# Last mixture stage: layer-norm statistics one group earlier, gates split before they are transposed, expert bias folded into the shared expert's product

### What is the reference?

```python
def _layernorm(x, axis=-1, eps=1e-05):
    m = jnp.mean(x, axis=axis, keepdims=True)
    v = jnp.var(x, axis=axis, keepdims=True)
    return (x - m) / jnp.sqrt(v + eps)

def _L1_ffn_ref(x, gate_W, W1, b1, W2, b2, Ws1, bs1, Ws2, bs2, route_scale):
    B, S, D, E, H, K = (4, 256, 128, 8, 64, 2)
    scores = jax.nn.sigmoid(x @ gate_W) * route_scale
    topk_scores, topk_idx = jax.lax.top_k(scores, K)
    topk_w = topk_scores / topk_scores.sum(-1, keepdims=True)
    onehot = jax.nn.one_hot(topk_idx, E, dtype=x.dtype)
    gate_full = jnp.einsum('bsk,bske->bse', topk_w, onehot)
    h = jax.nn.gelu(jnp.einsum('bsd,edh->bseh', x, W1) + b1, approximate=False)
    y = jnp.einsum('bseh,ehd->bsed', h, W2) + b2
    expert_out = jnp.einsum('bse,bsed->bsd', gate_full, y)
    shared = jax.nn.gelu(x @ Ws1 + bs1, approximate=False) @ Ws2 + bs2
    return expert_out + shared
...
    x = x + _L1_ffn_ref(_layernorm(x, axis=-1), ...)
    return x
```

### What was edited?

All of it lies in the last stage. The layer norm takes its mean and variance with DVE's aggregate instruction and its inverse root with a power on GpSimd (POOL); statistics of group g + 3 are taken in step g, so the root of a group is asked for one step before DVE normalises the group. The gates are rounded on DVE and put, high and low part side by side, in a tile of 32 columns for each sequence, so that one transpose brings both parts out as 16 rows (of 32), one ACT copy makes the operand of the spread, and one product with a doubled spread matrix takes the place of two. The shared expert's hidden units move to rows 64 to 127 of their chunk; ACT copies the transposed gates into rows 0 to 31 of that chunk, and the second weights of the shared expert hold b2 twice in rows 0 to 15, so that the separate bias product is left out. The low part of x and the split of the first weights move from DVE to POOL. On PE, ACT, DVE and POOL the loop over groups now has four groups ahead of it in straight code, not two.

```diff
--- before.py
+++ after.py
@@ -1440,10 +1440,10 @@
 
 def last_experts(nc, ps, s, NG, X, D, K, out):
 
-
     E, H = D.E, D.H
     C = E * H // P
     HW = (C + 1) * P
+    GR, SHARED = slice(0, 32), slice(P - H, P)
     with ExitStack() as ctx:
         def sb(name, shape, dt):
             return ctx.enter_context(nc.sbuf_tensor("last_" + name, shape, dt))
@@ -1455,17 +1455,19 @@
         HT = sb("HT", [P, 2, C + 1, GT], F32)
         HG = sb("HG", [P, 2, C, GT], F32)
 
-        GTr, GH, GL = sb("GTr", [P, 2, GT], F32), sb("GH", [P, 2, GT], F32R), sb("GL", [P, 2, GT], F32R)
+        GF = sb("GF", [P, 2, GT], F32R)
         SR = sb("SR", [P, C * P], F32R)
+        GH, GS = sb("GH", [P, GB, E], F32R), sb("GS", [P, GB, 32], F32)
         G = sb("G", [P, GB, E], F32)
         Ex, E1, Sg, Sc, SS = (sb(x, [P, GB, E], F32) for x in ("Ex", "E1", "Sg", "Sc", "SS"))
         sm, rsm = sb("sm", [P, GB], F32), sb("rsm", [P, GB], F32)
         XB = sb("XB", [P, 2, GB, P], F32)
         O = sb("O", [P, 2, GB, P], F32)
-        tl, T = ln_tiles(sb, "t"), select_tiles(sb, E)
-        def after_next(g):
-
-            return not isinstance(g, int) or g + 2 < NG
+        tl, T = short_norm_tiles(sb, "t"), select_tiles(sb, E)
+
+        def within(g, ahead):
+
+            return not isinstance(g, int) or g + ahead < NG
 
         HB, GP, YB, TP, RB = ps[:, 0:3, :], ps[:, 3:5, :], ps[:, 5, :], ps[:, 6, :], ps[:, 7, :]
         block = ctx.enter_context(nc.Block())
@@ -1503,7 +1505,9 @@
                 for c in range(C + 1):
                     k = (C + 1) * g + c
                     f = slice(c * P, (c + 1) * P)
-                    pe.wait_ge(s.w_split, 3)
+                    if c == 0:
+                        pe.wait_ge(s.w_split, 2)
+                        pe.wait_ge(s.xl_ready, g + 1)
                     before = (2, 2, C + 1, 3, 3)[c]
                     if some(k - before + 1):
                         pe.wait_ge(s.gelu_done, k - before + 1)
@@ -1515,19 +1519,19 @@
 
             def transpose_gates(g):
                 pe.wait_ge(s.gate_ready, g + 1)
+                pe.wait_ge(s.ex_ready, g + 1)
                 for b in range(GB):
-                    ins = pe.transpose(RB[0:E, b * P:(b + 1) * P], G[:, b, :], K.ident)
+                    ins = pe.transpose(RB[GR, b * P:(b + 1) * P], GS[:, b, :], K.ident)
                 ins.then_inc(s.g_transposed, 1)
 
             def spread_gates(g, par):
 
-                pe.wait_ge(s.gl_ready, g + 1)
+                pe.wait_ge(s.gt_ready, g + 1)
                 for c in range(C):
                     if some(C * g + c - 1):
                         pe.wait_ge(s.gated, C * g + c - 1)
-                    pe.matmul(GP[:, c % 2, :], SR[:, c * P:(c + 1) * P], GH[:, par, :], start=True, stop=False)
-                    pe.matmul(GP[:, c % 2, :], SR[:, c * P:(c + 1) * P], GL[:, par, :],
-                              start=False, stop=True).then_inc(s.g_spread, 1)
+                    pe.matmul(GP[:, c % 2, :], SR[GR, c * P:(c + 1) * P], GF[GR, par, :],
+                              start=True, stop=True).then_inc(s.g_spread, 1)
 
             def down(g, par, half):
                 if half == 0:
@@ -1539,8 +1543,7 @@
                     t = slice(b * P, (b + 1) * P)
                     for c in range(C):
                         pe.matmul(YB[:, t], HG[:, par, c, t], D.w2[:, c, :], start=c == 0, stop=False)
-                    pe.matmul(YB[:, t], HT[:, par, C, t], D.ws2, start=False, stop=False)
-                    ins = pe.matmul(YB[:, t], GTr[:, par, t], D.b2, start=False, stop=True)
+                    ins = pe.matmul(YB[:, t], HT[:, par, C, t], D.ws2, start=False, stop=True)
                 if half == 1:
                     ins.then_inc(s.y_done, 1)
 
@@ -1555,15 +1558,15 @@
                 spread_gates(g, par)
                 if not last:
                     up(g + 1, 1 - par)
-                if after_next(g):
+                if within(g, 2):
                     start(g + 2, par)
                 down(g, par, 0)
                 if not last:
                     transpose_gates(g + 1)
                 down(g, par, 1)
-                if after_next(g):
+                if within(g, 2):
                     router(g + 2, par)
-            over_groups(pe, NG, body)
+            over_groups(pe, NG, body, 4)
 
         @block.scalar
         def _(act):
@@ -1593,7 +1596,8 @@
                         if some(g - 1):
                             act.wait_ge(s.y_done, g - 1)
                     bank = c % 3
-                    act.activation(HT[:, par, c, :], HB[:, bank, :], ACT.Gelu, bias=D.b1[:, c:c + 1])\
+                    rows = slice(0, P) if c < C else SHARED
+                    act.activation(HT[rows, par, c, :], HB[rows, bank, :], ACT.Gelu, bias=D.b1[rows, c:c + 1])\
                        .then_inc(s.gelu_done, 1)
 
             def gates(g, par):
@@ -1602,42 +1606,37 @@
                     act.wait_ge(s.y_done, g - 1)
                 if some(C * (g - 1)):
                     act.wait_ge(s.g_spread, C * (g - 1))
-                act.activation(GTr[0:E, par, :], RB[0:E, :], ACT.Copy)
-                act.activation(GH[0:E, par, :], RB[0:E, :], ACT.Copy).then_inc(s.gt_ready, 1)
+                act.activation(GF[GR, par, :], RB[GR, :], ACT.Copy)
+                act.activation(HT[GR, par, C, :], RB[GR, :], ACT.Copy).then_inc(s.gt_ready, 1)
 
             high(0, 0)
             expo(0)
             high(1, 1)
             gelu(0, 0)
-            act.wait_ge(s.w_split, 3)
+            act.wait_ge(s.ht_cleared, 1)
             gates(0, 0)
             expo(1)
 
             def body(g, par, first, last):
                 if not last:
                     gelu(g + 1, 1 - par)
-                if after_next(g):
+                if within(g, 2):
                     high(g + 2, par)
                 if not last:
                     gates(g + 1, 1 - par)
-                if after_next(g):
+                if within(g, 2):
                     expo(g + 2)
-            over_groups(act, NG, body)
+            over_groups(act, NG, body, 4)
 
         @block.vector
         def _(dve):
-            def norm(g, par):
-                def free():
-                    if some(g - 1):
-                        dve.wait_ge(s.x_transposed, g - 1)
-                ln_vector(dve, s.ln, g, lambda b: seq(X, g, b), lambda b: XS[:, par, b:b + 1, :], tl, free)
-
-            def low(g, par):
-                dve.wait_ge(s.xh_ready, g + 1)
-                if some((C + 1) * (g - 1)):
-                    dve.wait_ge(s.h_done, (C + 1) * (g - 1))
-                dve.tensor_tensor(XL[:, par, :], XF[:, par, :], XH[:, par, :].bitcast(F32), ALU.subtract)\
-                   .then_inc(s.xl_ready, 1)
+            def statistics(g):
+                ln_stats(dve, s.ln, lambda b: seq(X, g, b), tl)
+
+            def normalise(g, par):
+                if some(g - 1):
+                    dve.wait_ge(s.x_transposed, g - 1)
+                short_apply(dve, s.ln, g, lambda b: seq(X, g, b), lambda b: XS[:, par, b:b + 1, :], tl)
 
             def gates(g):
 
@@ -1658,14 +1657,13 @@
                 if some(g):
                     dve.wait_ge(s.g_transposed, g)
                 dve.tensor_tensor(G[:, :, :], SS[:, :, :], rsm[:, :].unsqueeze(2).to_broadcast([P, GB, E]),
-                                  ALU.mult).then_inc(s.gate_ready, 1)
-
-            def split_gates(g, par):
-                dve.wait_ge(s.gt_ready, g + 1)
-                if some(C * (g - 1)):
-                    dve.wait_ge(s.g_spread, C * (g - 1))
-                dve.tensor_tensor(GL[0:E, par, :], GTr[0:E, par, :], GH[0:E, par, :].bitcast(F32), ALU.subtract)\
-                   .then_inc(s.gl_ready, 1)
+                                  ALU.mult).then_inc(s.gate_made, 1)
+                dve.wait_ge(s.gate_made, g + 1)
+                dve.tensor_copy(GH[:, :, :], G[:, :, :]).then_inc(s.gate_high, 1)
+                dve.wait_ge(s.gate_high, g + 1)
+                dve.tensor_copy(GS[:, :, 0:E], GH[:, :, :].bitcast(F32))
+                dve.tensor_tensor(GS[:, :, E:2 * E], G[:, :, :], GH[:, :, :].bitcast(F32), ALU.subtract)\
+                   .then_inc(s.gate_ready, 1)
 
             def apply(g, par):
                 for c in range(C):
@@ -1686,45 +1684,70 @@
                 dve.tensor_tensor(O[:, par, :, :], YB.rearrange("p (b d) -> p b d", b=GB),
                                   XB[:, par, :, :], ALU.add).then_inc(s.o_ready, 1)
 
-            norm(0, 0)
-
-            dve.memset(GTr[:, :, :].rearrange("p a t -> p (a t)"), 0.0).then_inc(s.w_high, 1)
-            dve.wait_ge(s.w_high, 1)
-            dve.tensor_copy(GH[:, :, :], GTr[:, :, :])
-            dve.tensor_copy(GL[:, :, :], GTr[:, :, :]).then_inc(s.w_split, 1)
-            dve.tensor_copy(SR[:, :], D.spread).then_inc(s.w_split, 1)
-            dve.tensor_copy(WH[:, :], D.w1).then_inc(s.w_high, 1)
-            dve.wait_ge(s.w_high, 2)
```

(84 more changed lines are left out.)

### Where does the old version spend its time?

One profiled execution on the slowest core, in us unless ns is written; L12 is line 12 of the kernel. 1 busy time (PEld: TensorE's weight loads), 2 busy tenths in 40 slices (PEclk: granted clock), 3 DMA queues, 4 the chain that ended last, 5 costly groups with the idle time before them and its releaser, 6 DMA issues. The chain is left out here.

```text
span 1765.7 us, 42746 instructions
## 1 busy us (share of the span) xinstructions
PE 1630.7 (92%) x16282; PEld 1345.6 (76%) x16282; DVE 985.4 (56%) x3364; ACT 889.4 (50%) x1358; POOL 676.4 (38%) x847
## 2 busy tenths in 40 slices
PE   6999989999659999999999999999999889995878
PEld 4767756666448988999999999999999756664666
DVE  4667645666766756435345354444454266666675
ACT  4767647676314344443444434444444377773543
POOL 3334343454444442454442644434535333221000
PEclk8999979999769999999999999999999999997999
DMA  5000000000020000010000100000000000000000
GB/s 162 3 3 3 3 13 14 8 8 2 1 84 1 1 1 0 1 55 1 1 0 1 66 1 1 1 1 1 1 1 0 7 14 14 7 1 1 13 13 24
DMA packets 18711, 23.58 MB, mean 13 GB/s; under 512 B 1648, under 2 KB 15472, under 8 KB 17520
## 3 DMA queue, kind: packets, MB, share of 16 engines
q1 hardware_dynamic: 18544, 21.28, 3.7%
HBM read 19.18 MB, written 2.10 MB: 12 GB/s over the span
## 5 line engine op out<-in xcount | busy, mean ns | idle before, releaser
L1237 ACT ACTIVATE moe_HT<-ps,moe_B 128x512 f32<-128x512 f32 x512 | 340.5, 691 | 371.8 <-PE ps L1154 371.0
L1167 PEld LDWEIGHTS ps<-moe_W,moe_HT 128*128 128x128 f32 x4096 | 476.9, 192 | 15.3 <-DVE moe_ACC L1332 5.8
L1167 PE MATMUL ps<-moe_W,moe_HT 128*128 128x128 f32 x4096 | 478.3, 275 | 4.3 <-DVE moe_ACC L1332 4.3
L1332 DVE SCALAR_TENSOR_TENSOR moe_ACC<-ps,moe_G,moe_ACC 128x128 f32<-128x128 f32 x384 | 107.8, 343 | 329.9 <-POOL moe_ACC L1413 200.1
L1152 PE MATMUL ps<-moe_XH,moe_WH 128*128 128x512 f32 x512 | 215.4, 421 | 0.0
L1403 POOL TENSOR_TENSOR moe_ACC<-Y,moe_SG 128x512 f32<-128x512 f32 x32 | 33.3, 1040 | 460.0 <-DVE moe_SG L1320 447.7
L1153 PE MATMUL ps<-moe_XH,moe_WL 128*128 128x512 f32 x512 | 203.2, 397 | 0.0
L1154 PE MATMUL ps<-moe_XL,moe_WH 128*128 128x512 f32 x512 | 202.7, 396 | 0.0
L718 DVE TENSOR_REDUCE negm_a<-ps 128x8 bf16<-128x1024 f32 x128 | 156.2, 1221 | 61.0 <-PE ps L366 56.9
L1413 POOL TENSOR_TENSOR moe_ACC<-moe_ACC,moe_TB 128x512 f32<-128x512 f32 x128 | 163.4, 1276 | 15.2 <-POOL moe_TB L1409 10.2
L627 ACT ACTIVATE PT_a<-ps 128x1024 f32<-128x1024 f32 x128 | 130.9, 1022 | 73.3 <-PE ps L408 70.0
(11 more groups left out here) (287 smaller groups left out, 3064.2 us busy)
## 6 DMA issues: line engine op xcount, KB each, us to landing
moe_W<-mw_d SPq DMA_DIRECT2D x6, 1024.0 KB, 6.0
CS<-ctx_d SPq DMA_DIRECT2D x16, 256.0 KB, 2.9
w_first<-mw_d SPq DMA_DIRECT2D x2, 1024.0 KB, 6.5
out_d<-last_O SPq DMA_DIRECT2D x8, 256.0 KB, 2.2
moe_B<-mb_d SPq DMA_DIRECT2D x4, 256.0 KB, 7.4
rows<-rows_d SPq DMA_DIRECT2D x1, 896.0 KB, 4.8
const<-const_d SPq DMA_DIRECT2D x1, 670.0 KB, 4.0
X<-x_d SPq DMA_DIRECT2D x2, 256.0 KB, 3.5
```

The lines of the kernel that those rows point to most:

```text
L1167: ins = pe.matmul(YB[:, e % 2, b * P:(b + 1) * P], HT[:, e % 2, c, b * P:(b + 1) * P], W2[:, l % 2, e, c, :], start=c == 0, stop=c == FC - 1)
L1237: act.activation(HT[:, e % 2, c, :], HB[:, c, :], ACT.Gelu, bias=B1[:, j:j + 1])\
L1332: ins = dve.scalar_tensor_tensor(out=seq(Y, g, b) if e == E - 1 else ACC[:, par, b:b + 1, :], in0=YB[:, e % 2, b * P:(b + 1) * P].unsqueez ...
```

### What were the times without the change?

| what | value |
|---|---|
| median of 3 runs | 1765.32 us (1762.52 to 1765.81) |
| the profiled execution: its own time, its span | 1767.6 us, 1765.7 us |
| busy over the span | PE 1630.7, DVE 985.4, ACT 889.4, POOL 676.4 us |
| start of the last stage's first DVE instruction on the chain | 1613.41 us |
| chain that ended last, page, by line | PE L1541 1%, DVE L1677 1%, DVE L146 1% of the span |
| last stage, bias products L1543 (PE) | x64, 12.9 us busy |
| last stage, second gate product L1529 (PE) | x32, 12.6 us busy |
| last stage, PE L1490 waited for last_XS of DVE L146 | 25.1 us in 8 waits |
| last stage, POOL L1725 (128x512) | x8, mean 1276 ns |

### Did it help?

New time over old: 0.9873, so faster.

The changed kernel takes 1743.65 us (median of four executions, 1742.32 to 1747.72), the kernel before beside it 1765.57 us: a ratio of 0.9873 with a 95% interval of 0.9858 to 0.9888. That is faster by 21.9 us (1.3 per cent), where 32 us were forecast, and 0.65 us above the upper end of the range.

What follows compares the result with a forecast made beforehand. One chain through DVE and PE was taken to bound the last stage: six steps with a norm give -22 us, the last two about 1 us each, the head -8 us, together -32 us, so 1733 us, range 1726 to 1743.

Steps and rivals of the forecast that it cites:

- its 4.06 us: Last stage, each step with a norm: DVE's statistics and Newton root, taken a step ahead, leave the chain, 4.06 us.
- POOL's root: Last stage's steps: root costs 1.02 us plus a small addition, with about 2.6 us before DVE asks for it.
- the leaner products: Each step: bias products gone 0.4 us, one spread product less 0.25 us, faster pacing of the others some 0.3 us.
- splitting the gates on DVE: Each step of the last stage: the split on DVE adds about 0.7 us.
- a step would fall by 3.7 us: Last stage's steps with a norm: all gains and losses sum to -3.7 us a step, from 16.84 us.
- -8 us for the head: Ahead of the first step: norms, fills and weight split shared with POOL take 9.3 us, not 17.3.
- -22 for the six steps: Six steps of the last stage with a norm: -3.7 us each, so -22 us.
- -2 for the last two: Last two steps of the last stage: a gain of about 1 us each.
- The 0.6 us that PE was to take back in a step: Each step: PE, first products still paced by GELU, nearly as long as DVE, takes back some 0.6 us.
- a rival with the clock low throughout: Last stage: PE's clock stays at 1.2 GHz, steps last 21 us, time about 1789 us; chance of slower 0.03.
- the first of the two terms: The second-to-last step of the last stage: a gain of about 1 us.
- DVE and POOL slowing one another: Named, with straight code fetched late, as a likelier loss than the low clock: a few us.

### Why was the prediction right in its direction and wrong in its size?

**The main cause of the gain is that statistics and root of the layer norm left the chain.** Before, DVE took 4.06 us of statistics and Newton root in each step ahead of the normalisation, and behind that stood the gates that PE needs; PE waited for the normalised group 1.3 to 2.5 us in each of the six steps with a norm. With the norm taken one group ahead (and with it the residual one group ahead and four groups of straight code, nothing else of the change), the kernel took 1737.53 us against 1767.59 (0.9828, 0.9807 to 0.9850), and its step fell from 16.84 to 13.14 us. Without the early norm, with all the rest of the change, it took 1779.93 us, slower than before. The prediction had this cause, and its 4.06 us, right. POOL's root (1.02 us, with 0.20 us for the addition) was never waited for once the steps had begun.

**The rest of the change, as made, was a loss.** It took 6 us of the gain back: 1743.65 us against 1737.53 with the early norm alone, and the intervals lie apart (0.9858 to 0.9888, and 0.9807 to 0.9850). PE has 76 products a step for 88, and yet is busy for 13.01 us of a step for 12.82. The forecast counted these parts as a small gain, 0.95 us a step for the leaner products less 0.7 us for splitting the gates on DVE.

**The step that failed is that TensorE's clock was put at full in the steps; a second cost, put at nothing in the sum, stood ready behind it.** The forecast said that a step would fall by 3.7 us, to about 13.1; the changed kernel's steady step is 13.67 us. The granted clock falls to its lower level, 1.2 GHz, for 3.4 us of each step, and the first products there take 0.43 us for 0.23. It falls about a microsecond behind the last of the products that spread the gates, which the change made over 32 rows instead of 128. With the 128 rows put back, the clock of a steady step is 1.00 and PE's busy time 11.30 us for 13.01; with each of the products over 32 rows done twice, so that their number is that of before, the clock still falls (0.88). So it is the rows of the contraction and not the count of products.

What the clock costs is read best from two kernels with the low part of x on DVE, which differ in the rows alone: with 32 rows 1743.54 us and a step of 13.67, with 128 rows 1734.01 us and a step of 12.22. In the profiles that is (13.67 - 12.22) x 5 = 7.3 us in the steady steps, 14.8 - 13.0 = 1.8 in the first, 12.61 - 10.83 = 1.8 in the seventh and 12.43 - 11.57 = 0.9 behind the eighth gating product, 11.7 us in all.

By parts of the stage the forecast had -8 us for the head, -22 for the six steps and -2 for the last two, together -32; the profiles show -6.5, -19.1 and +1.3, together -24.3. So 7.7 of the 10.7 us by which the forecast missed lie in the stage. The other 3 us are no wider than the scatter of what stands ahead of the stage, in code that the change does not touch: in the eight profiles at hand the stage begins between 1610.5 and 1618.0 us.

That the kernel with both costs taken away came to 1734.01 us, next to the 1733 forecast for the change as it was made, is luck. Its six steps gained 28.3 us and not 22, its head 6.2 and not 8, its last two steps 1.4 and not 2. The 0.6 us that PE was to take back in a step, paced by GELU, was not there: PE waited for no GELU in the steps any more.

The prediction did name a lower clock, but as a rival with the clock low throughout, 1789 us, and dismissed it since PE would be denser than before. That step of the argument failed: PE was denser (busy 13.01 of 13.67 us, for 13.49 of 16.84; longest wait behind the gating products 0.7 us) and the clock fell all the same. The last stage of the kernel before had falls too, but behind pauses of PE of 2.5 us in its first two steps; behind the pauses of 1.3 to 1.5 us in the next four the clock stayed up. The Trainium skill's page "TensorE: Matmul & The Clock Gate", section "HAM oscillation — how this bites in real kernels", puts the falls of its example down to PE's wait for a DMA between two groups of matmuls. No such wait stands ahead of these, so they have another cause.

**The last two steps were forecast to gain 1 us each; they lost 0.7 and 0.6.** They have no norm, so only the leaner products could help them, and the clock fell there too. With the clock kept up (128 rows, low part on DVE) they were 10.83 and 11.57 us, for 11.92 and 11.88 before: 1.1 and 0.3 us of gain, so the first of the two terms holds and the last was put too high.

**The head of the stage was forecast at -8 us and came to -6.5.** From the start of the stage to the end of the second group's transposes it took 11.1 us (17.3 before), where 9.3 were forecast. The order of the work was as predicted. Two normalisations of four instructions took 2.32 and 2.35 us for 1.12, as POOL was splitting the first weights (1.53 us) beside one and taking the low part of x (1.27 us) beside the other, and two gate operations were held as well.

**"DVE and POOL slowing one another" was named as a loss of a few us and left out of the sum. In the steps it cost nothing only because the clock hid it.** As changed, PE at half clock hands x over so late that POOL's low part starts behind the gates; with the low part on DVE the step stayed at 13.67 us. Once the clock was kept up, POOL's two operations fell onto the end of the gates, two DVE operations of 0.19 and 0.18 us took 1.08 and 1.17 us, and the step was 14.10 us, so that the repair of the clock alone brought nothing that the whole time shows (0.9853, 0.9831 to 0.9876, against 0.9873, 0.9858 to 0.9888). Only with both costs taken away was the step 12.22 us. Each of the two by itself leaves the kernel at 1742 to 1744 us, so their prices cannot be added up.

What stays open: how the two shares divide in the variant without the early norm, where the clock falls also behind PE's longer waits for the gates; how few rows bring the clock down, since only 32 and 128 were run; and why over 128 rows the clock still fell in the first step (0.87), and, where PE paused 2.15 us in each of five steps, behind one of these pauses and not behind the other four.

### What carries over to other kernels?

When a chain has been shortened, count what it was hiding: here PE became the limit, and its clock and POOL's operations beside DVE's chain, neither of which mattered at 16.84 us a step, decided between 13.67, 14.10 and 12.22. Take a change of several parts to pieces: one part alone gave more here than all together. A product over 32 rows took no less time than one over 128 (two of them 0.73 and 0.71 us), and padding it with zero rows that are there anyway can be the cheaper form. If a repair moves nothing, look for the wait that took its place before calling the cause wrong.

### What did the runs show of the hardware?

- The granted clock depends on more than whether PE is busy. Four products of 512 columns over 32 rows in a step, otherwise dense, were followed by 3.4 us at 1.2 GHz in every step; the same four over 128 rows, 96 of them zeros, were not, from the second step on. The two kernels, both with the low part of x on DVE, differ in nothing else; their steps are 13.67 and 12.22 us. Of the two levels the Trainium skill's page "TensorE: Matmul & The Clock Gate", Part 1, says that they are 1.2 and 2.4 GHz and that activity releases the higher one; products of 512 columns at 0.43 and 0.23 us agree with the two levels.
- A POOL operation on SBUF of 128x512 or more held some DVE operations up until it ended, however small these were: a copy of 128x32 took 1.17 us for 0.18, a product of two SBUF tiles 1.08 for 0.19, and the four instructions of a normalisation, 1.12 us together, took 2.32. Others were not held beside such an operation: a reciprocal (0.18 us), a reduction of 128x256 (0.42), the four statistics (0.86). Nor was the gating product, which has one input in PSUM: with 128 rows and the low part on DVE a residual of 1.29 us on POOL ran beside it, and the four took 2.58 us as ever. The Trainium skill's page "SBUF — State Buffer", section "SBUF: two separate sides", says that DVE operations with two SBUF inputs or in a two-port mode and GpSimd operations take a shared pair of ports in turn, for a whole instruction; these traces agree.
